# Cross-attention loop of a fused Perceiver layer on 8 cores: whole-head transposes and a ring of four score rows

**Profiler page.** How to read it: one execution, slowest core, us unless ns; L and a number is a source line. 1 busy time by engine, 2 the same in 40 slices (tenths; PEclk the granted TensorE clock), 3 DMA queues, 4 the chain that set the end, 5 groups by cost and what they waited for, 6 DMA issues and landing times.

```text
span 163.1 us, 2897 instructions; the slowest of 8 cores (158.3 to 163.1 us)
## 1 busy us (share of the span) xinstructions
PE 148.5 (91%) x1092; PEld 99.5 (61%) x1092; DVE 112.0 (69%) x252; ACT 91.0 (56%) x152; POOL 50.5 (31%) x64
## 2 busy tenths in 40 slices
PE   7878997999998999789999999999598976999994
PEld 7723892535856678556666666665465765454673
DVE  1436877863153665999999999999562444989751
ACT  3576444491221286599898989898711310964440
POOL 5400002100010400667767676666693101000000
PEclk9996998655555556999999999999999999999996
DMA  5999996447999999996000000002993000000000
GB/s 147 199 237 327 392 328 189 131 129 149 181 271 209 173 181 189 397 355 237 16 0 4 0 2 4 0 2 60 197 197 68 0 0 0 0 0 4 2 2 4
DMA packets 4414, 20.31 MB, mean 125 GB/s; under 512 B 752, under 2 KB 1264, under 8 KB 3312
## 3 DMA queue, kind: packets, MB, share of 16 engines
q1 hardware_dynamic: 4400, 20.13, 47.9%
HBM read 18.54 MB, written 1.59 MB: 123 GB/s over the span
## 4 chain that ended last, share of the span: by engine, by line
PE 73%; issue 8%; DVE 7%; DMA 6%; ACT 1%; SPq 1%; POOL 1%; POOLq 0%; DVEq 0%; ACTq 0%
PE ps L1120 18%; PE ps L1139 9%; DMA context<-in_ctx_t 6%; PE ps L1101 5%; PE ps L1033 5%; PE ps L1029 4%; PE ps L1235 4%; PE ps L1082 3%; PE ps L990 2%; PE ps L961 2%; PE ps L938 2%; DVE lg L775 2%; PE ps L1262 2%; PE ps L1244 2%; PE ps L1255 2%
## 5 line engine op out<-in xcount | busy, mean ns | idle before, releaser
L352 POOL TENSOR_TENSOR weighted<-pc,g_t 128x512 f32<-128x512 f32 x30 | 37.7, 1279 | 26.6 <-ACT pc L466 26.6
L775 DVE CUSTOM_DVE_ANT_0 lg<-ps,mask 128x2048 f32<-128x2048 f32 x16 | 36.6, 2290 | 4.6 <-PE ps L1101 4.2
L457 ACT ACTIVATE lg<-lg,cols 128x2048 f32<-128x2048 f32 x16 | 32.0, 2003 | 8.2 <-DVE cols L775 8.1
L1120 PE MATMUL ps<-start,lg 128*128 128x128 f32 x256 | 35.7, 285 | 0.9 <-ACT lg L457 0.9
L1120 PEld LDWEIGHTS ps<-start,lg 128*128 128x128 f32 x256 | 28.7, 145 | 12.6 <-issue 7.1
L785 DVE TENSOR_TENSOR weighted<-ps,g_t 128x512 f32<-128x512 f32 x34 | 21.8, 683 | 3.4 <-PE ps L1120 3.4
L466 ACT ACTIVATE pc<-ps 128x512 f32<-128x512 f32 x30 | 16.2, 583 | 1.8 <-PE ps L1120 1.8
L1139 PE MATMUL ps<-weighted,v 128*32 128x256 f32 x256 | 16.7, 384 | 0.0
L318 POOL TENSOR_TENSOR rstd<-ve,minus_half 128x1 f32<-128x1 f32 x6 | 3.7, 612 | 40.4 <-DVE ve L563 40.4
L938 PE MATMUL ps<-ones 128*128 128x128 f32 x72 | 13.6, 348 | 1.0 <-POOL ones L320 1.0
L938 PEld LDWEIGHTS ps<-ones 128*128 128x128 f32 x72 | 12.5, 260 | 1.8 <-POOL ones L320 1.0
(11 more groups left out here) (235 smaller groups left out, 218.6 us busy)
## 6 DMA issues: line engine op xcount, KB each, us to landing
keys_space<-k_dram SPq DMA_DIRECT2D x8, 384.0 KB
early<-in_wu SPq DMA_DIRECT2D x1, 2048.0 KB, 25.1
context<-in_wg SPq DMA_DIRECT2D x1, 2048.0 KB, 30.1
keys_space<-in_bgu SPq DMA_DIRECT2D x2, 1024.0 KB, 10.1
k_dram<-saved SPq DMA_DIRECT2D x6, 256.0 KB, 2.9
context<-in_ctx_t SPq DMA_DIRECT2D x2, 512.0 KB, 7.7
early<-in_mask SPq DMA_DIRECT2D x2, 512.0 KB, 9.4
context<-in_ctx_r SPq DMA_DIRECT2D x2, 512.0 KB, 12.1
```

The source lines that it names most:

```text
L352: pool.tensor_tensor(weights[i // 2 % 2][:, 4 * q:4 * q + 4, i % 2, :], pc[:, n % COPIES, :].rearrange("p (c n) -> p c n", c=4), g_t[:, 4 ...
L457: act.activation(ring[i % 3], ring[i % 3], ACT.Exp, bias=mn[:, i % 3:i % 3 + 1], scale=-1.0, accum_out=den1[:, i:i + 1]).then_inc(s["exp_r ...
L775: dve.tensor_tensor_reduce(ring[i % 3], ps[:, 0:4, :].rearrange("p a n -> p (a n)"), mask1[:, :], 1.0, FAR, ALU.add, ALU.min, mn[:, i % 3: ...
L1120: ins = tp(ps[:, bank, n * 128:(n + 1) * 128], ring[i % 3][:, c * 128:(c + 1) * 128], ident)
```

**Old kernel.**

- time, median of 3 runs: 166.47 us (164.68 to 215.26)
- the profiled execution's own time: 165.31 us
- span of its slowest core: 163.1 us (all cores 158.3 to 163.1)
- mean granted TensorE clock of that core: 0.870
- busy, share of span: TensorE 91%, VectorE 69%, ScalarE 56%, GpSimd 31%
- chain that ended last, largest lines: transposes L1120 18%, values L1139 9%, scores L1101 5%, mask L775 2%
- mask pass L775: x16, 2290 ns each
- exponentials L457: x16, 2003 ns each

**Reference program.**

```python
# six residual steps; x is (2, 128, 128), ctx is (2, 2048, 128)
x = x + xattn0(layernorm(x), ctx, ctx, ...)      # one head
x = x + attn0(...); x = x + ffn0(...)
x = x + xattn1(layernorm(x), ctx, ctx, group_prob, mask, ...)   # 16 heads: the part that changes
x = x + attn1(...); x = x + ffn1(...)            # soft mixture of 16 experts

# xattn1, dh = 8, H = 16, 128 queries, 2048 keys
q = split(query @ wq_k + wq_b); k = split(key_in @ wk_k + wk_b); v = split(value @ wv_k + wv_b)
logits = einsum('bhqd,bhkd->bhqk', q, k) / sqrt(dh) + (1 - mask) * -1e9
attn = softmax(logits, axis=-1) * group_prob[:, None]
out = einsum('bhqk,bhkd->bhqd', attn, v)
return merge(out) @ wo_k + wo_b
```

**Modification.** TensorE transposes all four quarters of head i in one go, in the order 2, 3, 0, 1, then gathers finished heads, computes the scores of head i + 3 and weighs values. The ring has four rows; the fourth lies in the buffer `saved`, which held the split keys. So scores, masks and exponentials run one head further ahead, and the scores and the mask of head 2 are issued before the loop, the scores ahead of the filler matmuls. The down weights and bias of the last mixture, which were loaded into `saved`, go to `second`, and are loaded after the gate weights.

```diff
--- before.py
+++ after.py
@@ -57,10 +57,14 @@
 
 
 
+ORDER = (2, 3, 0, 1)
+QUARTERS = tuple((i, q) for i in range(HEADS) for q in ORDER)
 TURN = (4, 5, 7)
-BANK = {(i, q): (2, 3, 4, 5)[q] if i == HEADS - 1 else TURN[(4 * i + q) % 3] for i in range(HEADS) for q in range(4)}
+LAST_BANKS = (2, 3, 4, 5)
+BANK = {(i, q): LAST_BANKS[ORDER.index(q)] if i == HEADS - 1 else TURN[QUARTERS.index((i, q)) % 3] for i, q in QUARTERS}
 VIA_COPY = tuple((i, q) for i in range(HEADS - 1) for q in (2, 3))
-ON_VECTOR = tuple((i, q) for i in range(HEADS) for q in range(4) if (i, q) not in VIA_COPY)
+ON_VECTOR = tuple(item for item in QUARTERS if item not in VIA_COPY)
+RING = 4
 COPIES = 3
 
 VALUE_BANKS = (6,) * (PAIRS_OF_HEADS - 2) + (0, 1)
@@ -155,7 +159,7 @@
         queries = sb("queries", [128, HEADS, N], BF16)
         v = sb("v", [128, C, D])
         lg = sb("lg", [128, 3, T])
-        ring = [lg[:, i, :] for i in range(3)]
+        ring = [lg[:, 0, :], lg[:, 1, :], lg[:, 2, :], saved[:, 0:T]]
         pc = sb("pc", [128, COPIES, 512])
         se = sb("se", [128, 8, D])
         se_t = sb("se_t", [128, NS])
@@ -163,8 +167,8 @@
 
         wg = context[:, :].rearrange("p (e f) -> p e f", e=E1)
         wu = early[:, :].rearrange("p (e f) -> p e f", e=E1)
-        wd = saved[:, 0:E1 * 2 * OWN].rearrange("p (e k o) -> p e k o", e=E1, k=2)
-        bd = saved[:, E1 * 2 * OWN:E1 * 2 * OWN + PAIRS * OWN].rearrange("p (k o) -> p k o", k=PAIRS)
+        wd = second[:, 0:E1 * 2 * OWN].rearrange("p (e k o) -> p e k o", e=E1, k=2)
+        bd = second[:, E1 * 2 * OWN:E1 * 2 * OWN + PAIRS * OWN].rearrange("p (k o) -> p k o", k=PAIRS)
         weighted = sb("weighted", [128, 2, 2 * T])
         weights = [weighted[:, i, :].rearrange("p (c h n) -> p c h n", c=C, h=2) for i in range(2)]
         p0_t = weighted[:, 0, 0:T]
@@ -286,13 +290,14 @@
 
             sp.wait_ge(s["s0_masked"], 4)
             sp.dma_start(wu, a["wu"]).then_inc(s["wu_in"], 16)
-            sp.dma_start(wd, a["wd"]).then_inc(s["wd_in"], 16)
-            sp.dma_start(bd, a["bd"]).then_inc(s["bd_in"], 16)
-
             sp.wait_ge(s["kp_psum"], 4)
             sp.wait_ge(s["vp_psum"], 4)
             sp.wait_ge(s["o0_psum"], 1)
             sp.dma_start(wg, a["wg"]).then_inc(s["wg_in"], 16)
+
+            sp.wait_ge(s["f0_psum"], 1)
+            sp.dma_start(wd, a["wd"]).then_inc(s["wd_in"], 16)
+            sp.dma_start(bd, a["bd"]).then_inc(s["bd_in"], 16)
 
             sp.wait_ge(s["scores_psum"], HEADS)
             for j in range(2):
@@ -454,11 +459,11 @@
 
             def exponentials(i):
                 act.wait_ge(s["scores_masked"], i + 1)
-                act.activation(ring[i % 3], ring[i % 3], ACT.Exp, bias=mn[:, i % 3:i % 3 + 1],
+                act.activation(ring[i % RING], ring[i % RING], ACT.Exp, bias=mn[:, i % RING:i % RING + 1],
                                scale=-1.0, accum_out=den1[:, i:i + 1]).then_inc(s["exp_ready"], 1)
 
             def copy_quarter(i, q):
-                act.wait_ge(s["pt_psum"], 4 * i + q + 1)
+                act.wait_ge(s["pt_psum"], place((i, q), QUARTERS))
                 n = VIA_COPY.index((i, q))
                 if n >= COPIES:
 
@@ -476,17 +481,15 @@
                 copy_queries(n)
             exponentials(0)
             copy_queries(4)
+            exponentials(1)
             for i in range(HEADS):
-                heads_done = i % 2 == 0 and i >= 4
-                if heads_done and i < HEADS - 2:
-                    copy_heads(i // 2 - 2)
-                if i + 1 < HEADS:
-                    exponentials(i + 1)
-                if heads_done and i == HEADS - 2:
-                    copy_heads(i // 2 - 2)
-                for q in range(4):
+                for q in (2, 3):
                     if (i, q) in VIA_COPY:
                         copy_quarter(i, q)
+                if i % 2 == 0 and i >= 4:
+                    copy_heads(i // 2 - 2)
+                if i + 2 < HEADS:
+                    exponentials(i + 2)
             copy_heads(PAIRS_OF_HEADS - 2)
             copy_heads(PAIRS_OF_HEADS - 1)
 
@@ -769,17 +772,19 @@
                 if i == 0:
                     dve.wait_ge(s["mask1_ready"], 1)
                 dve.wait_ge(s["scores_psum"], i + 1)
-                if i >= 3:
-
-                    dve.wait_ge(s["pt_psum"], 4 * (i - 2))
-                dve.tensor_tensor_reduce(ring[i % 3], ps[:, 0:4, :].rearrange("p a n -> p (a n)"), mask1[:, :], 1.0, FAR,
-                                         ALU.add, ALU.min, mn[:, i % 3:i % 3 + 1]).then_inc(s["scores_masked"], 1)
+                if i == RING - 1:
+                    dve.wait_ge(s["k_saved"], 16 * 2 * PARTS)
+                if i >= RING:
+
+                    dve.wait_ge(s["pt_psum"], 4 * (i - RING + 1))
+                dve.tensor_tensor_reduce(ring[i % RING], ps[:, 0:4, :].rearrange("p a n -> p (a n)"), mask1[:, :], 1.0, FAR,
+                                         ALU.add, ALU.min, mn[:, i % RING:i % RING + 1]).then_inc(s["scores_masked"], 1)
 
             def by_group(i, q):
 
                 if i == 0:
                     dve.wait_ge(s["g_in"], 16)
-                dve.wait_ge(s["pt_psum"], 4 * i + q + 1)
+                dve.wait_ge(s["pt_psum"], place((i, q), QUARTERS))
                 if q == 0 and i % 2 == 0 and i >= 4:
                     dve.wait_ge(s["pv_psum"], i // 2 - 1)
                 dve.tensor_tensor(weights[i // 2 % 2][:, 4 * q:4 * q + 4, i % 2, :],
@@ -802,14 +807,15 @@
             dve.wait_ge(s["se_root"], 1)
             dve.scalar_tensor_tensor(out=se_shift[:, :], in0=se_mv[:, :, 0:1].rearrange("p t o -> p (t o)"), scalar=-1.0,
                                      in1=se_rstd[:, :], op0=ALU.mult, op1=ALU.mult).then_inc(s["se_shift"], 1)
+            mask_scores(2)
             for i in range(HEADS):
-                for q in range(4):
+                for q in ORDER:
                     if (i, q) in ON_VECTOR:
                         by_group(i, q)
                 if i % 2 == 0 and 4 <= i:
                     sum_partials(i // 2 - 2)
-                if i + 2 < HEADS:
-                    mask_scores(i + 2)
+                if i + RING - 1 < HEADS:
+                    mask_scores(i + RING - 1)
             sum_partials(PAIRS_OF_HEADS - 2)
             sum_partials(PAIRS_OF_HEADS - 1)
             dve.wait_ge(s["exp_ready"], HEADS)
@@ -1104,9 +1110,9 @@
 
             def transpose_quarter(i, q):
                 bank = BANK[i, q]
-                if q == 0:
+                if q == ORDER[0]:
                     pe.wait_ge(s["exp_ready"], i + 1)
-                before = [(j, r) for j in range(i + 1) for r in range(4) if (j, r) < (i, q) and BANK[j, r] == bank]
+                before = [item for item in QUARTERS[:QUARTERS.index((i, q))] if BANK[item] == bank]
                 if bank < 4:
                     pe.wait_ge(s["scores_masked"], HEADS)
                 elif not before:
@@ -1117,7 +1123,7 @@
                     pe.wait_ge(s["pg_dve"], place(before[-1], ON_VECTOR))
                 for n in range(4):
                     c = 4 * q + n
-                    ins = tp(ps[:, bank, n * 128:(n + 1) * 128], ring[i % 3][:, c * 128:(c + 1) * 128], ident)
+                    ins = tp(ps[:, bank, n * 128:(n + 1) * 128], ring[i % RING][:, c * 128:(c + 1) * 128], ident)
                 ins.then_inc(s["pt_psum"], 1)
 
             def weigh_values(g, half):
@@ -1157,15 +1163,15 @@
                 spread_queries(n)
             scores(1)
             pe.wait_ge(s["queries_ready"], 4)
+            scores(2)
             keep_busy("first exponentials", 6)
             for i in range(HEADS):
-                for n in range(3):
-                    transpose_quarter(i, n)
+                for q in ORDER:
+                    transpose_quarter(i, q)
                 if i % 2 == 0 and i >= 4:
                     gather_heads(i // 2 - 2)
-                if i + 2 < HEADS:
-                    scores(i + 2)
-                transpose_quarter(i, 3)
+                if i + RING - 1 < HEADS:
+                    scores(i + RING - 1)
                 if i >= 2:
                     weigh_values(i // 2 - 1, i % 2)
             for half in range(2):
```

**Predicted.** The prediction took TensorE to set the pace in the cross-attention loop, with VectorE nearly full. Its terms, -1.6 - 1.75 + 0.6 + 2.7, summed to about 0, giving 166.1 us, range 163.6 to 168.4.

**Effect.** The edit cost 2.5% of the run time.

| | kernel before | changed kernel |
|---|---|---|
| time, median | 165.57 us (163.66 to 215.26, 4 runs) | 168.31 us (167.30 to 168.93, 4 runs) |
| ratio to the kernel before | | 1.0246, 95% interval 1.0137 to 1.0356 |
| profiled execution | 165.31 us, slowest span 163.1 | 167.91 us, slowest span 166.0 |
| TensorE busy, slowest core | 148.5 us (91%) | 149.7 us (90%) |

A forecast was written before the change was run, and what follows sets the result against it.

The forecast's parts named there:

- third term, the start of the loop: Before the loop: TensorE idles about 2.3 us for head 1's mask, first transposes 3.0 to 3.3 us later, 2.7 us lost.
- gain in the loop: Loop of the heads: 1.6 us and 1.75 us won, 0.6 us lost, a gain of 2.75 us.
- the term for the even heads: Six even heads: ScalarE copies two quarters before the finished heads, just after TensorE wants them; 0.1 us each, 0.6 us lost.
- sixteen transposes in one run: Loop: unsplit transposes save 0.1 to 0.15 us for each of thirteen heads, about 1.6 us won.
- the wait ahead of the last head's transposes: Loop's end: scores, mask and exponential come a head earlier, so TensorE's 1.75 us wait for ScalarE goes.
- rival, a clock held back by the idle stretch: Loop's start: two heads' transposes at half clock add some 3 us, to 169.5 us; chance of slower 0.08.

**Why the forecast of no change was wrong.**

The forecast was 166.1 us, no change; the changed kernel took 168.31 us, 1.0246 times the kernel before (1.0137 to 1.0356). It had added up a gain of 2.75 us in the loop of the heads and a loss of 2.7 us ahead of it, and nothing elsewhere.

**The main cause of the slowdown: the scores of head 2 ahead of the filler matmuls.** They need the PSUM banks that VectorE's mask pass of head 1 is still reading. The filler, matmuls whose result nobody reads, had covered that pass; now TensorE idles 2.49 us, computes the scores for 1.04 us, and runs the 2.93 us of filler afterwards. From the first mask pass to the first transposes the cores take 9.92 us on average where they took 6.43. With only these two lines exchanged in the changed kernel, this stretch fell to 7.39 us, and the kernel took 165.38 us in comparable executions, where the kernel before took 163.01 us on the same chip. In another pair of kernels on that chip, which differ in nothing else, the exchange was worth 169.43 against 164.84 us, of which 2.6 us lie between the first mask pass and the last value matmul. Put into the kernel before by themselves, the early scores lengthened the stretch to the first transposes to 9.96 us, and that to the last value matmul from 67.6 and 67.1 us in its two profiles to 69.6 us.

**The forecast's third term, the start of the loop, was right in mechanism and too small.** It foresaw that TensorE would idle for the mask pass and run the whole filler afterwards: first transposes 3.0 to 3.3 us later, 2.7 us left at head 3. Measured on the slowest cores 3.5 and 3.26 us. It had about 2.3 us of idle time, where it was 2.49, and allowed the scores 0.6 to 1.0 us; at the half clock they took 1.04. The stretch from the first transposes to those of head 3 gave back 0.27 us there, not the 0.3 to 0.6 it had been counted on for. The remainder, with the scores put behind the filler again, is 0.6 us on the slowest cores (18.45 against 17.87 us from first mask to head 3).

**The forecast's gain in the loop was mis-sized: 2.75 us forecast, 1.25 us measured from head 3 to the last value matmul. This is the step that failed, and within it the term for the even heads.** The forecast had 1.6 us from sixteen transposes in one run, 1.75 us from the wait ahead of the last head's transposes, and against them 0.6 us, 0.1 in each of six even heads, because ScalarE would copy the finished heads later. The first two came about as forecast: odd heads took 3.47 us instead of 3.58, and head 14, where the wait was, 3.50 us instead of 5.08. But even heads took 4.09 us instead of 3.81. Without a wait such a head would take 3.69 us, an odd head and the 0.22 us of the two gathering transposes, so what the new order lost there was 0.40 us a head, four times the term. Over the six even heads, of which the first lost 0.49 and the last 0.35 us, that is 2.4 us where the forecast had 0.6. Against that, 0.54 us of the 1.25 are no gain at all: with the scores one head further ahead, one set of them has left this stretch for the start of the loop.

In the old order four transposes (0.59 us) stood between scores and value matmuls, and behind them VectorE finished its sum over the finished heads, which the value matmuls wait for. The new order took that cover away, and it also asks for the quarters that VectorE multiplies last, so that its products and then the sum come late. The forecast looked at ScalarE's copy alone. The trace does show that wait (0.11 us, and a slower restart of the gathering transposes, 0.44 us instead of 0.22), but with the copy moved ahead the loop took 49.01 us instead of 49.06, since TensorE then stood 0.33 us for the sum instead. With the gathering put in the middle of the transposes and the sum ahead of VectorE's products, the same loop took 46.68 us. So 2.3 us of the loop's gain lay in that order of waits; which of the two moves gave how much was not tried.

**The forecast's rival, a clock held back by the idle stretch, came without its price.** It said that two heads' transposes at half speed would add some 3 us. Two views of core 1 of the changed kernel and one of core 4 before; the column behind the busy times is the granted clock:

```profile
61.00:62.00 1.00, 0.53 (x4) 0.16 (x4) 0.40 (x3) 0.64 (x1) 0.00 (x0) 0.50 1.11 180
...
66.00:67.00 1.00, 1.00 (x7) 1.00 (x6) 0.00 (x0) 0.60 (x1) 0.00 (x1) 0.50 1.01 426
67.00:68.00 1.00, 1.00 (x9) 0.83 (x8) 0.26 (x1) 0.89 (x2) 1.00 (x1) 0.90 0.88 377
68.00:69.00 1.00, 1.00 (x9) 0.58 (x9) 1.00 (x3) 1.00 (x1) 1.00 (x2) 1.00 1.16 492
```

```profile
63.00:64.00 1.00, 1.00 (x6) 1.00 (x5) 0.69 (x1) 0.91 (x2) 0.00 (x0) 0.50 1.41 238
64.00:65.00 1.00, 1.00 (x8) 0.56 (x7) 0.69 (x1) 0.28 (x1) 0.00 (x0) 0.81 0.94 188
65.00:66.00 1.00, 1.00 (x12) 0.84 (x9) 0.73 (x1) 0.47 (x2) 0.54 (x1) 1.00 0.56 213
```

The clock rises from 1.2 to 2.4 GHz at about 67.2 us in the one, after the idle stretch, and at about 64.4 us in the other. Counted from the first mask pass, the rise comes 5.9 to 9.1 us later on all 40 cores of the five profiles without the idle stretch (both of the kernel before, and those with the scores behind the filler), and 9.5 to 12.7 us later on all 24 cores of the three profiles with it. The means are 6.6 to 7.9 us against 10.7 to 11.5 us. The Trainium skill, on the page "TensorE: Matmul & The Clock Gate", section "What's actually happening", states that a gate sets this clock by how busy the engine has lately been. The traces agree in so far as the kernels with 2.49 us more of idle time got the full clock later.

But the transposes were put off as well, by 3.5 us. From the first transposes to those of head 3 the changed kernel took 10.52 us on average, the kernel before 10.87 and 10.37, so nothing of those 3 us was added there on top of the delay. What a late clock costs shows between cores of one kernel: in the changed one this stretch took 11.1 us on the three cores where the clock rose 12.1 to 12.2 us after the first mask pass, and 10.1 us on the four where it rose 9.5 to 10.0 us after it. The filler ran at 1.2 GHz in both kernels, 2.93 us in each.

**Not forecast: the part behind the loop, +1.41 us on the slowest cores, +0.9 to +1.2 on average.** The forecast put nothing here. On 4 of 8 cores of the changed kernel the clock falls once more from 2.4 to 1.2 GHz, for about 3.4 us. Core 1 of the changed kernel, then core 4 of the kernel before:

```profile
137.00:141.00 4.00, 3.32 (x18) 3.13 (x19) 1.71 (x5) 0.92 (x5) 0.00 (x0) 0.73 0.00 0
141.00:145.00 4.00, 3.66 (x14) 1.92 (x13) 3.57 (x7) 2.32 (x7) 0.00 (x0) 0.84 0.00 0
```

```profile
136.00:140.00 4.00, 3.54 (x20) 2.52 (x21) 3.00 (x7) 1.50 (x8) 0.00 (x0) 1.00 0.00 0
```

The same piece of work in the timelines of the two, first the changed kernel:

```profile
137.18 0.33 PE L939 MATMUL ps<-start,xn 128*128 128x128 f32 x1 [1.14 <-DVE xn L570]
...
138.01 3.02 PE L1218 MATMUL ps<-t,se_t 128*128 128x128 f32 x16 [0.50 <-DVE t L850]
```

```profile
136.46 2.05 PE L1212 MATMUL ps<-t,se_t 128*128 128x128 f32 x16 [0.51 <-DVE t L844]
```

This fall is the whole difference on the slowest cores: from the last value matmul to TensorE's last instruction it is 38.5 us in the changed kernel and 37.1 before. Over all 64 cores of the eight profiles it is 38.5 to 38.8 us on the 26 cores with the fall, and 36.8 to 37.1 us on the other 38. None of 16 cores in two profiles of the kernel before shows it, against 26 of 48 in the changed kernel and the five variants. The moved weight loads are not its cause: the kernel before with the early scores alone, whose loads are as before, has it on 5 of 8 cores, and 40.7 us behind the loop. Nor is the delay at the start of the loop alone: the variant with the gathering and the sum moved, at 162.66 us, does without that delay and has the fall as well.

What the traces show beside it is a matter of timing. Each fall begins 71.7 us after the rise at the loop's start. It came on exactly those cores on which this moment lay 12.9 to 14.1 us behind the end of the last value matmul, just after TensorE had waited 1.14 and 0.50 us for VectorE; every core, of whatever kernel, has these waits. On the other 38 cores the moment 71.7 us after the rise lay 10.8 to 12.6 or 14.3 to 15.4 us behind it, and the clock stayed up. In the two profiles of the kernel before it lay at 10.8 to 12.4 us on every core; a rise that comes later in the work, or a shorter loop, moves it further behind the loop, and the change and its variants bring one or both. No run moved this moment by itself, so the tie is seen and not shown by a run, and what brings the fall is open.

**What to carry to other kernels.**

Before work is issued further ahead, ask what its first instance waits for, and what stood in that place: filler belongs ahead of the instruction that waits, not behind it. When the order of a loop on a nearly full engine is changed, list every wait that the moved pieces used to cover, those on small instructions too; here the waits for a copy of 0.4 us on ScalarE and a reduction of 0.21 us on VectorE, both covered before, cost 2.4 us. And repair one such wait only after looking at which comes second: with the copy moved alone, the loop gained 0.05 us, with gathering and sum moved too, 2.4 us.

**What the runs showed of the hardware.**

- 2.49 us of idle TensorE at the half clock went with a return to full clock some 3 to 4 us later (means 10.7 to 11.5 us after the first mask pass against 6.6 to 7.9). Between cores of the changed kernel, a rise 2.1 to 2.7 us later went with 1.0 us more from the first transposes to head 3.
- Before it rises, the clock stayed at 0.5 through whole microseconds in which TensorE's busy share reads 1.00, both in the kernel before (63 to 64 us) and in the changed one (66 to 67 us). A full busy share does not mean full clock.
- The fall behind the loop came on the cores that had it 71.7 us after the rise at the loop's start (67.2 to 138.9 us on core 1 of the changed kernel), and cost TensorE 1.4 to 2.0 us (38.5 to 38.8 us behind the loop against 36.8 to 37.1). The same kernel had it on some cores and not on others.
- A wait costs more than its length. In the chain of waits two gathering transposes took 0.22 us unhindered and 0.44 us right after a wait, sixteen value matmuls 1.00 and 1.07 us.
